# A wait for the first weight block ahead of the rotary tables in the sync engine's load queue

## The diff under test

Behind the loads of half of x tile 0 and x tile 1, the sync engine waits for the semaphore that the first weight block raises when it has landed. Rotary table 0 and all its later loads are issued after that. Nothing is computed otherwise, and no load is added or dropped.

```diff
             load_first_x(sp, 0)
             load_x(sp, 1)
+            sp.wait_ge(ld_w[0].sem, 16)
             load_rotary(0)
             load_x(sp, 2)
             load_rotary(1)
```

## The program it belongs to

```python
# attention part, on layernorm(x)
q, k = rotary((x @ Wq.T), (x @ Wk.T)); q = q * dk ** -0.5
v = x @ Wv.T
scores = einsum('bhtd,bhsd->bhts', q, k) * decay_mask
o = einsum('bhts,bhsd->bhtd', scores, v)
o_g = o * rsqrt(mean(o * o) + eps) * g_norm_w * silu(x @ Wg.T)
x = x + o_g @ Wo.T
# expert part, on layernorm(x)
shared = silu(x @ sh_up_w + sh_up_b) @ sh_down_w + sh_down_b
comb = top-2 of softmax(x @ gate_w.T), normalized
h = silu(einsum('nd,edh->neh', x, up_w) + up_b)
y = einsum('ned,ne->nd', einsum('neh,ehd->ned', h, down_w) + down_b, comb)
x = x + y + shared
```

## Where the time went without the edit

| quantity | value |
| --- | --- |
| time, median of 3 runs | 136.29 us (135.94 to 136.64) |
| time of the profiled execution | 135.79 us |
| its span in the profile | 134.0 us |
| TensorE (PE) busy | 128.3 us, 96% |
| VectorE (DVE) busy | 104.5 us, 78% |
| ScalarE (ACT) busy | 71.0 us, 53% |
| GpSimd (POOL) busy | 45.0 us, 34% |
| 576 KB load of expert weights UW: issue, and issue to landing | at 6.65 us, 5.3 us |

### One profiled run, no edit

How to read it: one execution, slowest core, us unless ns; L and a number is a source line. 1 busy time by engine, 2 the same in 40 slices (tenths; PEclk the granted TensorE clock), 3 DMA queues, 4 the chain that set the end, 5 groups by cost and what they waited for, 6 DMA issues and landing times.

```text
span 134.0 us, 3604 instructions
## 1 busy us (share of the span) xinstructions
PE 128.3 (96%) x1359; PEld 101.3 (76%) x1359; DVE 104.5 (78%) x335; ACT 71.0 (53%) x138; POOL 45.0 (34%) x64
## 2 busy tenths in 40 slices
PE   5989999999999999999999999999999999999991
PEld 5977888989889886797686668866566656789991
DVE  3889999999989989839989942999646444498783
ACT  3459978546665248743462676227637444445240
POOL 6624599381847021609331350840020000000000
PEclk9999999999999999999999999999999999999999
DMA  3999900000000000284000004940069300000022
GB/s 96 309 371 326 346 26 5 0 5 2 5 0 5 0 5 0 92 361 188 0 0 5 0 5 152 393 165 0 5 199 397 116 0 0 0 0 0 0 86 78
DMA packets 8661, 12.53 MB, mean 94 GB/s; under 512 B 1298, under 2 KB 5676, under 8 KB 8644
## 3 DMA queue, kind: packets, MB, share of 16 engines
q1 hardware_dynamic: 7940, 11.71, 25.2%
q10 hardware_dynamic: 704, 0.59, 1.5%
HBM read 11.20 MB, written 1.10 MB: 92 GB/s over the span
## 4 chain that ended last, share of the span: by engine, by line
PE 86%; DVE 4%; DMA 4%; ACT 2%; issue 2%; ACTq 1%; DVEq 0%
PE bY L1294 18%; PE bU L1118 10%; PE bU L1119 8%; PE bU L1120 8%; PE bA L1194 6%; PE bA L1267 5%; PE bA L1162 4%; PE bU L1213 4%; DMA W<-wqkvg 4%; PE bU L1204 2%; PE bA L1188 2%; PE bU L1154 2%; PE bM L1239 1%; PE bM L1213 1%; PE bM L1233 1%
## 5 line engine op out<-in xcount | busy, mean ns | idle before, releaser
L517 ACT ACTIVATE HB<-bU,UB 128x512 f32<-128x512 f32 x36 | 24.7, 687 | 29.3 <-PE bU L1120 28.5
L1294 PE MATMUL bY<-HG,DW 128*128 128x512 f32 x48 | 24.6, 594 | 0.0
L1118 PE MATMUL bU<-XH,UWH 128*128 128x512 f32 x36 | 22.9, 635 | 0.0
L906 DVE TENSOR_TENSOR HG<-CB,HB 128x512 f32<-128x512 f32 x24 | 15.8, 684 | 5.8 <-ACT HB L517 4.2
L363 POOL TENSOR_TENSOR RR<-SS,NHALF 128x8 f32<-128x8 f32 x8 | 13.1, 1641 | 18.5 <-DVE SS L794 18.5
L1119 PE MATMUL bU<-XL,UWH 128*128 128x512 f32 x36 | 14.2, 395 | 0.0
L1120 PE MATMUL bU<-XH,UWL 128*128 128x512 f32 x36 | 14.2, 394 | 0.0
L775 DVE TENSOR_TENSOR SC<-bA,MASK 128x512 f32<-128x512 f32 x16 | 10.2, 678 | 1.9 <-PE bA L1162 1.9
L377 POOL TENSOR_SCALAR VE<-MV 128x2 f32<-128x2 f32 x8 | 2.4, 303 | 25.2 <-DVE MV L819 25.2
L1118 PE MATMUL bU<-WH,XH 128*128 128x256 f32 x34 | 10.5, 308 | 0.1
L1118 PEld LDWEIGHTS bU<-XH,UWH 128*128 128x128 f32 x36 | 6.8, 189 | 4.6 <-issue 4.1
(11 more groups left out here) (177 smaller groups left out, 303.5 us busy)
## 6 DMA issues: line engine op xcount, KB each, us to landing
CB<-scratch SPq DMA_DIRECT2D x12, 512.0 KB, 5.7
ROT<-rotary_tables SPq DMA_DIRECT2D x8, 256.0 KB, 4.7
X<-x SPq DMA_DIRECT2D x7, 128.0 KB, 5.0
out<-OUT SPq DMA_DIRECT2D x7, 128.0 KB, 3.0
UW<-upw SPq DMA_DIRECT2D x1, 576.0 KB, 5.3
DW<-dnw SPq DMA_DIRECT2D x1, 576.0 KB, 4.4
W<-wqkvg ACTq DMA_DIRECT2D x1, 256.0 KB, 4.7
W<-wqkvg ACTq DMA_DIRECT2D x1, 128.0 KB, 2.9
```

What stands on the lines that cost most here:

```text
L517: act.activation(HB[:, k, :], bU[(g * (E + 1) + k) % 2][:, :], ACT.Silu, bias=UB[:, e:e + 1]).then_inc(hid.sem, 1)
L906: dve.tensor_tensor(HG[:, k % RING, :], CB[:, k - 1, :], HB[:, k, :], ALU.mult).then_inc(gated.sem, 1)
L1118: pe.matmul(out_, ah, bh, start=start, stop=False)
L1294: pe.matmul(bY[:, :], DW[:, e * P:(e + 1) * P], HB[:, 0, :] if k == 0 else HG[:, k % RING, :], start=(k == 0), stop=(k == E)).then_inc(dow ...
```

## On the chip

The kernel needs nearly the same time, 0.49% more.

The kernel with the wait took 136.78 us (median of 20 runs, 135.71 to 137.65), the kernel before 136.17 us (20 runs). The ratio is 1.0049 with a 95% interval of 1.0029 to 1.0070: slower by 0.6 us, not faster by 0.4. A ratio with its interval compares all executions of both kernels, so it can differ by up to 0.3% from the quotient of the two medians; one execution of the run with the expert weights behind the x tiles fell in a slower state and is left out.

What follows compares the result with a forecast made beforehand. The prediction took the kernel as bound by arrival of weights where the change acts, with TensorE hardly stopping after that. At most 0.67 us gained, part given back, counted as 0.4: 136.3 - 0.4 = 135.9 us, 8 times in 10 between 135.1 and 137.0.

Steps and rivals of the forecast that it cites:

- The competition ahead of the second weight block: DMA engines at the start: 256 + 128 + 256 KB no longer compete with 384 KB of weights; second block lands by 5.8.
- The gain of at most 0.67 us at the start: Scalar engine's wait for the second weight block, before TensorE's first gate product: at most 0.67 us, or 0.5%, gained.
- X tile 2 in time, at 7.2 to 7.6 us: Vector engine's statistics, wanted near 7.5: tile issued between 4.3 and 4.7, landing in time after 2.9 us; some loss remains.
- the loads far back in the queue: Sync engine's queue behind the wait: everything goes out some 2 to 2.5 us later.
- its strongest way to the other side: Third x tile lands at 9.5, vector engine and TensorE start 1.4 us later, late expert weights hold scalar engine: 137.5 us.

Runs made afterwards that it cites:

- both reorderings: Changed kernel with three small loads ahead of the wait and rotary tables 2 and 3 behind x tile 5: ratio 0.9996 (0.9973 to 1.0018) to the kernel before.

## Looking back

### Why the prediction of a gain was wrong

The main cause: while the sync engine waits, the DMA engines run dry (100 GB/s between 4 and 6 us against 279 before), the later loads land up to 4 us later, and two of them now land after they are wanted. In the profiled execution, the longest of 20, the scalar engine stood 2.06 us for the expert weights and the vector engine 1.52 us for x tile 4; TensorE, waiting 1.46 us for the work behind them, started the second block of scores at 22.58 instead of 20.72 us. With the same wait, and only two rotary tables of 256 KB moved behind these two loads, neither was waited for and the loss became a gain (0.9974). Over 20 executions the loss is smaller, 0.6 us (ratio 1.0049, 1.0029 to 1.0070), since the landings vary.

**The competition ahead of the second weight block: right.** The prediction said that without the tables the block would land by 5.8 us and the scalar engine would lose its 0.67 us. It landed 3.6 us after its issue instead of 4.7, and the cast started at 5.70 instead of 6.47. The Trainium skill, "DMA: Bandwidth & Descriptors", section "Queues, rings and completion order", says that each DMA engine takes turns between the queues that have work for it, packet by packet. That agrees with this row: less traffic in the sync engine's queue brought the scalar engine's load in 1.1 us sooner.

**The gain of at most 0.67 us at the start: right in size, and it is there to be had.** With the same wait, and only rotary tables 2 and 3 moved behind the expert weights and x tiles 4 and 5, the kernel took 135.58 us against 135.98 (ratio 0.9974, 0.9960 to 0.9989). With no wait and three small loads issued ahead of the first table it took 135.34 us (0.9959, 0.9942 to 0.9977).

**X tile 2 in time, at 7.2 to 7.6 us: too early, though the cost was near.** It was issued at 4.94 instead of 4.3 to 4.7 us and landed near 8.1, about 3.2 us after its issue; the 2.9 us of the forecast had been taken from another load in another queue. It cost the vector engine 0.51 us, which gave back what had been won in that execution. In the traces of the six other kernels with the same wait it cost 0 to 0.46 us. The prediction had allowed 0.67 - 0.4 = 0.27 us for it, about half.

**The step that failed: the loads far back in the queue, put at nothing in the sum.** The prediction saw that everything behind the wait goes out 2 to 2.5 us later, but set off only x tile 2 against the gain. It named the expert weights only in its strongest way to the other side, and tied them to a late x tile 2; x tile 4 it did not name. Yet the profile before had the expert weights issued at 6.65 and landed 5.3 us later, at 11.95, and their cast at 13.66 without a wait: a slack of 1.7 us against a move of 2.6 us. Their landing moved by even more, 3.9 us in the profiled execution, as the rate stayed at 249 GB/s from 6 to 12 us against 352. Part of that is that small loads of 0.5 and 4 KB take as much of the queue's time as tables of 256 KB, 0.4 to 0.5 us each: with three of them issued ahead of the wait the kernel took 136.05 us, as long as before (1.0003). So the loads left out of the sum outweighed the gain that was right.

**Is it the expert weights or x tile 4?** The expert weights by themselves, and x tile 4 less surely. With the expert weights alone made later, behind the x tiles, the kernel with the wait took 139.37 us (ratio 1.0230), the scalar engine waiting 2.99 us, while x tile 4 was in time. With the cast of the expert weights moved out of reach, the wait still cost 0.65 us against the same kernel without it, and x tile 4 held the vector engine 0.79 us; that difference of 5 and 6 executions is hardly clear of noise. In the changed kernel the two waits run side by side, so curing one alone leaves the other.

**Is it the late issue?** No. In the kernel before, with the expert weights issued at 9.07 us, nearly as late as in the changed kernel, they landed at 12.9 and the time did not move (1.0002, 0.9983 to 1.0021). There the DMA engines had been busy all along. And with the wait placed two loads later, behind another 384 KB, the loss was gone (0.9980, 0.9952 to 1.0009).

**Open:** why loads land at different times in the same queue (the expert weights at 15.9 us in the profiled execution of the changed kernel, at 14.65 in that of the same kernel with only their cast moved); what kept the rate at 248 to 283 GB/s between 6 and 12 us in the traces with a wait, also where the queue offered 427; where the gain comes from when the small loads go behind x tile 2 (0.9973), since the second weight block landed no sooner in that trace; and why, with the wait and both reorderings, x tile 3 was 0.89 us late in the profiled execution and the executions fell in two heaps 0.9 us apart.

### What to carry to other kernels

A wait in a load queue must be priced at the far end of the queue: take, for each later load that some engine's fixed order wants, the slack between landing and first use, and compare it with the bytes not moved while the queue is held. To clear the way for an urgent load, first fill the gap with small loads that take issue time and hardly any bytes, or put loads with late deadlines behind. The first gained without a wait (0.9959). The second kept the gain of the wait (0.9974); without the wait, with the output weights moved too, it gained nothing (1.0002). Both together with the wait gave no clear gain either (0.9996), so each order has to be measured. When an order is changed, look at every engine that reads a moved load: here the output weights on GpSimd were the third deadline, unseen until they were missed by 2.92 us.

### What the runs showed of the hardware

The issue of a load took the sync engine's queue 0.43 to 0.47 us in most rows, plus about 0.04 us to the next, for 0.5 KB as for 576 KB. With a backlog this cannot be seen; without one it holds back what comes behind: three small loads less ahead of them let the expert weights go out 1.6 us sooner.

The kernel before with only the expert weights' cast and remainder moved some 15 us later was 1.3% slower, and no wait for a load shows why. GpSimd took the remainder of the expert weights from 29.99 to 32.6 us, and beside it one vector instruction with two operands in SBUF took 2.87 us. The timeline of GpSimd and the vector engine in that kernel:

```profile
29.99 2.65 POOL L384 TENSOR_TENSOR UWL<-UW,UWH 128x1152 fp32r<-128x1152 f32 x1
...
30.32 2.87 DVE L767 TENSOR_TENSOR QKR<-RA,RB 128x512 f32<-128x512 f32 x1
```

The same vector instruction in the kernel before, with GpSimd idle:

```profile
30.30 0.68 DVE L767 TENSOR_TENSOR QKR<-RA,RB 128x512 f32<-128x512 f32 x1
```

2.2 us more, in a busy row: the profile counts it as work, not as idle time. TensorE then stood 1.43 us at 34.51. The third block of scores started at 27.59 us against 27.56 in before and the fourth at 36.70 against 35.03, so the loss of 1.7 us lies there; no run took the two instructions apart. In the kernel before the GpSimd instruction runs from 15.06 to 17.7 us, beside vector instructions that read PSUM or a single tensor; the rotary product among them took 0.66 us at 17.10, and 0.68 us at 30.90 with GpSimd idle, so nothing is lost there. The Trainium skill, "SBUF — State Buffer", section "SBUF: two separate sides", says that a vector instruction with two SBUF inputs and a GpSimd instruction that reads SBUF lock each other out of a shared port pair for a whole instruction; the 2.87 us agree with that.
